# Edge sort and attention kernel: eight sort chunks in place of seven, clearing transfers spread out, z rows of 66 words, the score's constant added per edge, ee on GpSimd

### What is the reference?

```python
h   = relu(layernorm(x))
agg = segment_sum(edge_attr_64, src)                  # 64 words of each edge to its source node
x   = x + relu(concat(h, agg) @ W1 + b1) @ W2 + b2
h   = relu(layernorm(x))
z   = h @ W_fc.T
ex  = edge_attr_2 @ W_edge.T
# a constant of the whole graph, from second and third moments of z over all edges:
mk(k, s) = signed_root_k(mean((z[s] - mean(z[s])) ** k))      # s = src, dst; k = 2, 3
a   = z[src] @ blk0 + z[dst] @ blk3 + ex @ w_e + sum(mk(k, s) @ Wm[k].T @ blk)
w   = segment_softmax(leaky_relu(a), dst)
out = x + segment_sum(w * (z[src] + ex @ W_e2n.T), dst)
```

### Which lines change?

Six parts:

1. `MS` goes from (16, 30, 40, 38, 32, 24, 16) to (8, 20, 34, 38, 34, 26, 20, 16). Chunks begin at macros 0, 8, 28, 62, 100, 134, 160, 180, and groups are 41, 65, 93, 101, 93, 77, 65, 57, in all 592.
2. Clearing: buffer 1's four transfers come at ACT's macros 1, 3, 5, 7, buffer 2's at 12, 16, 20, 24, one at a time (`FILLS`); before, all four stood together at macro 1 and at macro 20. The floor fill's nine transfers move to macros 28 to 44, one at every second. A one-element activation stands ahead of the wait for the first rank product.
3. `z_dram` has rows of 66 words. Whole rows of `z_sb` are stored; its column 65 is set to 1.0 by one POOL memset after the last layer's products (`s_one`), and gathers bring 66 words. The memsets of `zg` go.
4. `z_out` copies column 65 of the product into `t_sb` and columns 0 to 64 into `z_sb`; `t_sb` is stored without c; DVE adds `c_sb` to each edge's score in the loop, in a three-operand instruction where there was a two-operand one.
5. The means stay in PSUM, in bank 1, and `differences` reads them there; the copy into `sums` goes.
6. `ee` is made by POOL, after its last scatter, with two `tensor_scalar`, one `tensor_tensor` and a memset; DVE's three instructions go.

```diff
-MS = (16, 30, 40, 38, 32, 24, 16)
+MS = (8, 20, 34, 38, 34, 26, 20, 16)
-BUF = (0, 1, 2, 1, 2, 1, 2)
+BUF = (0, 1, 2, 1, 2, 1, 2, 1)
+FILLS = {m: (b, (k,)) for b, first, gap in ((1, 1, 2), (2, A0[1] + 4, 4)) for k in range(4) for m in (first + k * gap,)}
...
             sp.wait_ge(s_tst, 144)
+            sp.wait_ge(s_one, 1)
             for c in range(NB // CZ):
                 sp.wait_ge(s_z, c + 1)
                 sp.dma_start(z_dram.rearrange("(p b) c -> p b c", p=P)[:, c * CZ:(c + 1) * CZ, :],
-                             z_sb[:, c * CZ:(c + 1) * CZ, 0:ZW]).then_inc(s_zst, 16)
-            sp.wait_ge(s_t, 1)
+                             z_sb[:, c * CZ:(c + 1) * CZ, :]).then_inc(s_zst, 16)
...
-            pool.wait_ge(s_add, GRP * G0[NCH])
-            for s in range(SL):
-                chain(g_.memset(zg[:, s, :, ZW:ZW + 1], 1.0))
+            pool.wait_ge(s_e2, 16 * (NM // 2 + 1))
+            pool.wait_ge(s_col, NM)
+            pool.wait_ge(s_dp, NM)
+            pool.wait_ge(s_prep_sb, 1)
+            ee_2 = zg_flat[:, NT:2 * NT]
+            chain(g_.tensor_scalar(ee_2, e2_sb[:, :, 1], q_sb[:, 1:2], None, ALU.mult))
+            chain(g_.tensor_scalar(ee_sb[:, :], e2_sb[:, :, 0], q_sb[:, 0:1], None, ALU.mult))
+            chain(g_.tensor_tensor(ee_sb[:, :], ee_sb[:, :], ee_2, ALU.add))
+            chain(g_.memset(ee_sb[0:DUP, (NM - 1) * G:NT], OFF))
+            pool.wait_ge(s_o, NC)
+            g_.memset(z_sb[:, :, ZW:ZW + 1], 1.0).then_inc(s_one, 1)
...
-                            out=zg[:, s, g, 0:ZW], out_offset=None, in_=z_dram[:, :],
+                            out=zg[:, s, g, 0:ZW + 1], out_offset=None, in_=z_dram[:, :],
...
+            a_.activation(f_e[:, 0:1], ones_f[:, 0:1], ACT.Copy)
             act.wait_ge(s_split, 1)
             for m in range(NM):
-                if m == 1:
-                    zero_fill(1)
-                if m == A0[1] + 4:
-                    zero_fill(2)
+                if m in FILLS:
+                    zero_fill(*FILLS[m])
...
+                if m == A0[2]:
+                    act.wait_ge(s_tabi, 1)
+                if m % 2 == 0 and 0 <= m - A0[2] < 18:
+                    floor_fill((m - A0[2]) // 2)
...
-            dve.wait_ge(s_idx, NM)
-            dve.wait_ge(s_col, NM)
-            dve.wait_ge(s_e2, 16 * (NM // 2 + 1))
-            ch(v_.tensor_scalar(ee_sb[:, :], e2_sb[:, :, 0], q_sb[:, 0:1], None, ALU.mult))
-            ch(v_.scalar_tensor_tensor(out=ee_sb[:, :], in0=e2_sb[:, :, 1], scalar=q_sb[:, 1:2], in1=ee_sb[:, :],
-                                       op0=ALU.mult, op1=ALU.add))
-            ch(v_.memset(ee_sb[0:DUP, (NM - 1) * G:NT], OFF))
...
-                    ins = v_.tensor_copy(z_sb[:, at:at + n, :],
-                                         banks[2 + k][:, 0:n * (D + 2)].rearrange("p (b f) -> p b f", b=n))
+                    zs = banks[2 + k][:, 0:n * (D + 2)].rearrange("p (b f) -> p b f", b=n)
+                    v_.tensor_copy(z_sb[:, at:at + n, 0:ZW], zs[:, :, 0:ZW])
+                    ins = v_.tensor_copy(t_sb[:, at:at + n], zs[:, :, D + 1])
...
-            ch(v_.tensor_copy(sums.rearrange("p a d -> p (a d)"), banks[5][:, 0:2 * D]))
+            sums = banks[1][:, 0:2 * D].rearrange("p (a d) -> p a d", a=2)
...
-            v_.tensor_scalar(t_sb[:, :], z_sb[:, :, D + 1], c_sb[:, 0:1], None, ALU.add).then_inc(s_t, 1)
...
-                v_.tensor_tensor(f_s[:, q % 2, :], zg[:, q % SL, :, D], ee_sb[:, bass.ds(col, G)], ALU.add)
+                v_.scalar_tensor_tensor(out=f_s[:, q % 2, :], in0=zg[:, q % SL, :, D], scalar=c_sb[:, 0:1],
+                                        in1=ee_sb[:, bass.ds(col, G)], op0=ALU.add, op1=ALU.add)
```

More of the change, by code:

```diff
@@ L96, in gnn_kernel @@
         sorted_dram = [nc.dram_tensor(f"sorted_dram{b}", (TILES[b] * P, EW), F32, kind="Internal").ap() for b in range(3)]
-        z_dram = nc.dram_tensor("z_dram", (NPAD, ZW), F32, kind="Internal").ap()
+        z_dram = nc.dram_tensor("z_dram", (NPAD, D + 2), F32, kind="Internal").ap()
         t_dram = nc.dram_tensor("t_dram", (1, NROWS), F32, kind="Internal").ap()
@@ L191, in gnn_kernel @@
         tmp_m2 = sb("tmp_m2", [P, NM])
-        sums = sb("sums", [P, 2, D])
         mom = sb("mom", [P, 4, D])
@@ L314, in gnn_kernel @@
         s_root = sem("s_root")
-        s_t = sem("s_t")
         s_tst = sem("s_tst")
@@ L366, in gnn_kernel @@
         s_res = sem("s_res")
+        s_one = sem("s_one")
         s_out = sem("s_out")
@@ L605, in _, with zero_fill @@
             load_rows(act, dst, 1, s_dst)
-            def zero_fill(b):
+            def zero_fill(b, quarters):
                 view = sorted_dram[b].rearrange("(p r) c -> p (r c)", p=P)
@@ L611, in zero_fill @@
                 n = min(k for k in range(1, w + 1) if w % k == 0 and w // k <= G * P)
-                for k in range(4):
+                for k in quarters:
                     act.dma_start(view[:, k * w:(k + 1) * w].rearrange("p (r c) -> p r c", r=n),
@@ L617, in _ @@
             act.wait_ge(s_zrow, 1)
-            zero_fill(0)
+            zero_fill(0, range(4))
             with nc.allow_non_contiguous_dma(reason="small transposed weights"):
@@ L630, in _, with floor_fill @@
             act.dma_start(wm_sb[:, 1, :], W_m2).then_inc(s_w, 16)
-            act.wait_ge(s_tabi, 1)
-            view = tab_dram.rearrange("(p r) c -> p (r c)", p=P)
-            for h in range(9):
+            def floor_fill(h):
+                view = tab_dram.rearrange("(p r) c -> p (r c)", p=P)
                 act.dma_start(view[:, h * floor_w:(h + 1) * floor_w],
@@ L1043, in _ @@
             for a in range(2):
-                ins = t_.matmul(banks[5][:, a * D:(a + 1) * D], ident[0:2, a:a + 1].to_broadcast([2, P]),
+                ins = t_.matmul(banks[1][:, a * D:(a + 1) * D], ident[0:2, a:a + 1].to_broadcast([2, P]),
                                 mabs[0:2, 0, :], start=True, stop=True)
@@ L1653, in _ @@
                         dve.wait_ge(s_zg[s], it * (16 * G) + 16 * G)
-                        cm(v_.tensor_tensor(s_sb[:, :], zg[:, s, :, D], ee_sb[:, bass.ds(col, G)], ALU.add))
+                        cm(v_.scalar_tensor_tensor(out=s_sb[:, :], in0=zg[:, s, :, D], scalar=c_sb[:, 0:1],
+                                                   in1=ee_sb[:, bass.ds(col, G)], op0=ALU.add, op1=ALU.add))
                         cm(v_.tensor_scalar(zg[:, s, :, ZW + 1:RW], e2_sb[:, bass.ds(col, G), :], 0.0, None, ALU.add))
```

### What does the profiler show before the change?

How to read it: one execution, slowest core, us unless ns; L and a number is a source line. 1 busy time by engine, 2 the same in 40 slices (tenths; PEclk the granted TensorE clock), 3 DMA queues, 4 the chain that set the end, 5 groups by cost and what they waited for, 6 DMA issues and landing times.

```text
span 4372.8 us, 59009 instructions
## 1 busy us (share of the span) xinstructions
PE 2328.2 (53%) x12234; PEld 1894.1 (43%) x12235; DVE 2996.3 (69%) x9228; ACT 2104.8 (48%) x8934; POOL 3021.7 (69%) x3168
## 2 busy tenths in 40 slices
PE   3436666657777887879987333333333333333332
PEld 1125445545665675768877232222222222222222
DVE  6726655566667777878765777767777677777776
ACT  1648777777777777742032333333333333333332
POOL 2767777777777777777203777777777777777774
PEclk7556555555555556655578555555555555555555
DMA  9263333334443444445315222222222221112212
GB/s 291 52 190 77 82 79 86 82 78 95 95 95 83 101 101 96 106 99 110 75 20 41 36 37 36 36 35 36 36 35 36 35 35 35 36 36 35 36 35 81
DMA packets 727228, 308.45 MB, mean 71 GB/s; under 512 B 660868, under 2 KB 660996, under 8 KB 726793
## 3 DMA queue, kind: packets, MB, share of 16 engines
q1 hardware_dynamic: 610093, 156.83, 18.8%
q0 software_dynamic: 100352, 105.37, 10.8%
q10 hardware_dynamic: 16476, 43.13, 3.0%
HBM read 202.21 MB, written 102.65 MB: 70 GB/s over the span
## 4 chain that ended last, share of the span: by engine, by line
POOL 47%; issue 19%; PE 12%; DVE 8%; DMA 6%; ACT 5%; ACTq 2%; DVEq 1%; SPq 1%; POOLq 0%
POOL zg L596 28%; POOL sorted_dram L569 19%; PE half_banks L907 7%; DMA z_sb<-sorted_dram 4%; ACT half_banks L767 1%; DVE work L1232 1%; ACT z_sb L645 1%; DMA sorted_dram<-ea_sb,idx 1%; PE half_banks L1054 1%; ACTq L613 1%; ACT ohp L661 1%; ACT ohj L663 1%; DVE half_banks L1562 1%; DVE work L1592 1%; DVE half_banks L1559 1%
## 5 line engine op out<-in xcount | busy, mean ns | idle before, releaser
L569 POOL DMA_INDIRECT sorted_dram<-ea_sb,idx x1568 | 1523.7, 972 | 563.4 <-issue 466.1
L596 POOL DMA_INDIRECT zg<-z_dram,idx x1568 | 1489.2, 950 | 607.3 <-issue 606.1
L907 PE MATMUL half_banks<-z_sb,zg 128*128 128x65 f32 x4536 | 1013.1, 403 | 433.4 <-DVE work L1232 403.8
L907 PEld LDWEIGHTS half_banks<-z_sb,zg 128*128 128x128 f32 x4536 | 961.4, 313 | 604.7 <-DVE zg L1245 595.1
L767 ACT ACTIVATE half_banks<-half_banks,f_s 128x80 f32<-128x80 f32 x1568 | 358.6, 316 | 776.6 <-DVE half_banks L1562 776.6
L1065 PE MATMUL low_banks<-ident,f_top 128*80 128x128 f32 x196 | 85.2, 435 | 1063.8 <-DVE f_top L1595 1063.8
L645 ACT ACTIVATE z_sb<-z_sb 128x98 f32<-128x98 f32 x1568 | 420.3, 270 | 462.8 <-DVE z_sb L1169 402.5
L1232 DVE TENSOR_TENSOR work<-work,half_banks 128x65 f32 x2268 | 490.7, 216 | 141.6 <-PE half_banks L907 65.2
L661 ACT ACTIVATE ohp<-trow,zg 128x128 bf16<-128x128 f32 x1568 | 476.7, 386 | 163.9 <-PE half_banks L885 155.6
L1065 PEld LDWEIGHTS low_banks<-ident,f_top 128*80 128x80 f32 x196 | 27.9, 142 | 1101.8 <-DVE f_top L1595 1101.8
L1245 DVE TENSOR_TENSOR zg<-half_banks,away 128x256 f32<-128x256 f32 x1134 | 472.7, 418 | 2.0 <-issue 1.0
(11 more groups left out here) (277 smaller groups left out, 3289.1 us busy)
## 6 DMA issues: line engine op xcount, KB each, us to landing
z_sb<-sorted_dram SPq DMA_DIRECT2D x567, 132.0 KB
ea_sb<-in_edge_attr_dram SPq DMA_DIRECT2D x195, 256.0 KB
sorted_dram<-ea_sb,idx POOLq DMA_INDIRECT x1568
zg<-z_dram,idx POOLq DMA_INDIRECT x1568, 2.4
sorted_dram<-big_b ACTq DMA_DIRECT2D x4, 3465.0 KB, 32.2
sorted_dram<-big_b ACTq DMA_DIRECT2D x4, 3333.0 KB, 30.8
f_t<-t_dram SPq DMA_DIRECT2D x196, 40.0 KB, 2.9
sorted_dram<-big_b ACTq DMA_DIRECT2D x4, 1881.0 KB, 22.7
```

The costliest lines, as they stand in the source:

```text
L569: g_.indirect_dma_start(out=sorted_dram[BUF[c]][:, :], out_offset=bass.IndirectOffsetOnAxis(ap=idx[:, m % 4, g:g + 1], axis=0), in_=ea_sb[ ...
L596: g_.indirect_dma_start(out=zg[:, s, g, 0:ZW], out_offset=None, in_=z_dram[:, :], in_offset=bass.IndirectOffsetOnAxis(ap=idx[:, s, g:g + 1 ...
L907: ins = t_.matmul(banks[4 + n % 2][:, u * AW:(u + 1) * AW], oh_step[:, n % 2, u, :], es_sb[:, n % 4, u, 0:AW], start=True, stop=True)
```

### What were the times without the change?

| | before |
|---|---|
| median of 3 runs | 4373.44 us |
| profiled execution, its own time | 4374.66 us |
| its span | 4372.8 us |
| first scatter starts | 61.20 us |
| tail, from about | 2107 us |
| `ee` begins | 2223.05 us |
| first gather starts | 2354.89 us |

### Did it help?

The edit saved 1.5% of the run time.

The changed kernel takes 4306.74 us, median of 4 runs (4304.48 to 4307.85), against 4373.88 for the kernel before beside it: ratio 0.9847, 95% interval 0.983 to 0.9864. The forecast was 4315 (4298 to 4342), faster. Against the profiled execution before, the span falls from 4372.8 to 4304.4 us.

A forecast was written before the change was run, and what follows sets the result against it. POOL's scatters and gathers, issued without a break, bound the kernel; gains come where POOL waits. Terms sum to -58.6 us from 4374.66: 4316.1 by profile, 4315 as a median, range 4298 to 4342.

The forecast's parts named there:

- First scatter: Start of the kernel: eight fewer macros to count (-7.6 us) and ACT free sooner (-2.3), in all -9.9 us.
- Clearing: Early sort loop: buffer 1's transfers no longer block ACT, -16.4 us; buffer 2's no longer delay sorted rows, -18.6 us.
- Late waits: Last chunk of the sort loop: fewer groups per macro shorten POOL's waits, -5.5 us, bounds 0 and -7.1.
- Crowd on DVE: Macros 3 to 6: counts and bases crowd DVE, leaving macro 5 no slack, +3 us, bounds 0 and +15.
- Rival 1: Waits of macros 1 and 21 only moved; half of 35 us comes back, 4332 us; chance 0.14.
- ee on GpSimd: Tail: DVE's instructions leave the path, -3.0 us; POOL's three get in DVE's way, +5 us, bounds 0 and 18.
- Rival 3: Tail: POOL's ee holds DVE for all its time, +13 us over the term, 4328 us; chance 0.08.
- z's way out: Last copy of z to first gather: whole-row stores land sooner, -15.1 us, bounds -13.1 and -17.5.
- The two copies and the moved sums: Release to last copy of z: extra copy of column 65 +0.5 us, copy into sums gone -0.3, together +0.2.
- Gathers beside the moments: Start of the gathers: all four cubes hold gathers, differences none, +1.7 us, bounds -9 and +12.
- Wider gathers: Attention loop: gathers of 66 words instead of 65 cost 0, upper bound +34 us.
- rivals 2 and 5: Gathers: 66 words cost 11 to 22 ns more, chance 0.10; each grows by more than 0.037 us, slower, chance 0.02.

The follow-up runs named there:

- the control: The kernel before, run once more unchanged: 4384.88 us, ratio 1.0001 to the runs of before beside it.
- the two variants: Changed kernel with POOL's ee held back until the last group is added, 4304.78 us; with POOL's three ee instructions cut into eight pieces each, 4301.34 us.
- the control's profile: Profile of the changed kernel run once more unchanged: 4307.59 us, ratio 0.9829 to the kernel before.

### Why was the prediction right?

- **First scatter** (-9.9, measured -15.8): the steps named were too few. The counts gave 7.6 and ACT's late start 2.3, but POOL's earlier start gave DVE some 6 us more at the head (rank 0 at 40.79 where 54.36 - 7.6 = 46.8 was reckoned; before, DVE waited 5.05 us there for POOL). That start is a side effect of `ee` on POOL, as one small instruction does the same. Its worth is nearer 4 us: rank 0 moves by 3.7 with the instruction in the kernel before, and the first scatter by 3.8 with it in the changed one. The other 2 belong to the first profile of the kernel before, in which POOL began at 14.31 us, and at 12.59 in the control. The reason given for ACT's 2.3 was half of it: the smaller clearing of chunk 0's buffer freed ACT too, and beside it moving the floor transfers is worth only 0.6 to 1.1 us.
- **Clearing** (-16.4 and -18.6, measured -35.0 in the waits at macros 1, 21 and 22): right, for the reason given. Putting it back costs 31 us. But buffer 2's transfers delay loads as before, in four waits of 7.4 to 12.5 us that POOL does not feel; the forecast expected none over 10.
- **Late waits** (-5.5, bounds 0 and -7.1): -8.0, all of it; the table of chunks brings it. It is beyond the bound because 1.5 us were a gap on POOL ahead of 2087.8 us that the profile puts to "issue", so that the earlier trace rows does not hold it.
- **Crowd on DVE** (+3): it came as reckoned and cost nothing. Macro 5 was ready 61.3 us after the first scatter (60.8 in the forecast), but POOL was later than reckoned: it came to it after 63.5 us and not 60.1, without a wait, its first scatters being long. So 2.2 us of slack were left, and the loop without its waits grew by 0.5 us. Rival 1 needed 17. The 25 more groups cost nothing that shows, PE being busy 1428 of 2003 us in the loop.
- **ee on GpSimd** (+5 and -3, measured +1.6 together): the mechanism was right, the sum in part luck. POOL's part is dearer than taken: without it the tail would be 114.7 to 114.9 (the two variants), so it costs 6.6; the step mis-sized is that of +5. DVE's three instructions cost 3.3 (118.1 less 114.8). The other 1.7 us, between the tail of 119.8 before and 118.1 with `ee` on DVE, no term had and no run explains; two profiles of the changed kernel differ by 1.3 there. Rival 3's price of 18 was not reached, as POOL's three took 12.1 us and not 21.
- **z's way out** (-15.1): -15.9, store landing in 2.6 us where 4.0 was taken. The two copies and the moved sums: +0.7.
- **Gathers beside the moments** (+1.7): +2.6. The four long ones are 9.9 us over the usual 0.94 in place of 9.3, as all four cubes now hold a gather and no difference does; the two cubes back to back hold one each (3.52 and 3.03), not one for up to 6. 1.7 us is the wait for a slot at 2364.9. The cover was said to fail by 2.5 at most; in the control's profile it fails by 3.0. The wait of 10.48 us for `f_t` is gone, as said, but no run puts c back into t alone, so what part 4 is worth is not shown. And the gather in the earlier trace rows was misread: it ends 0.8 us behind the difference beside it, not with it.
- **Wider gathers** (0): 0.6 ns a gather, 0.9 us in all, the long ones included; rivals 2 and 5 fall.

The rule that the prediction took from the Trainium skill, "SBUF — State Buffer", section "Who interferes with whom", is borne out with DVE as the loser: `away`, with two SBUF inputs, waited 2.2 to 3.0 us for POOL. It would have given 18 us by the forecast's wrong length of POOL's instructions; with their measured 12.1 us, the three waits are 7.7 us together and the tail lost 6.6. With POOL's DMAs as the loser, that section of the Trainium skill says that in a probe `tensor_copy` stalled them and `tensor_tensor` did not. Here the measurement decides otherwise: beside a cube, a `tensor_tensor` with both inputs in SBUF, a gather took 3.0 to 4.0 us, and beside a difference with one operand in PSUM 0.94 to 0.95. The prediction also left out that the Trainium skill's rule for instructions with one SBUF input excepts modes that use both ports; whether the copies at the end of this document ran in one, no trace shows.

The sum fell 9.8 us short of the profile. Of this, some 6 are POOL's start, 2.5 the late waits, 2.5 the crowd that cost nothing and 1.2 the store and the tail, less 2.3 in the copies of z, the gathers and behind them. The range held the time, but the largest part of the miss, POOL's start, was in none of the terms that its lower end was drawn from.

### What carries over to other kernels?

When one engine issues without a break, ask of each stretch which engine lets it begin, and sum the idle time between the stretches: here all of the 68 us came from time in which POOL had nothing to issue, none from a shorter scatter or gather. Large transfers that delay loads need not go: issued one at a time they made waits short enough to stay hidden, worth 31 us here. Long instructions on GpSimd beside a loop of short ones on VectorE should be cut into pieces (6.7 us of the tail here), and large VectorE operations beside GpSimd's DMAs should take one operand from PSUM (7 us here). A part that seems worth nothing can hide two effects of opposite sign, which only a table of stretches shows.

### What was not expected of the hardware?

- An ordinary POOL instruction behind the two reductions over partitions waits 6.9 to 7.8 us (ten profiles), and in kernels that have one POOL's first such instruction comes at 2.5 us of the execution, not at 12 to 14 (eleven profiles with one, three without: 12.59, 12.81 and 14.31). What is done in that time the profile does not name.
- In the kernel with `ee` behind the tail, three of DVE's copies from SBUF to SBUF, with one input each, took 3.87, 4.48 and 3.66 us beside POOL's three instructions, where the changed kernel has 0.25 and 0.42: a copy is held as `away` is. The first:

```profile
2164.57 3.87 DVE L1431 COPY cnt_sb<-work 128x98 f32<-128x98 f32 x1 [0.76 <-DVE work L1243]
```

- The kernel before takes 10 to 11 us more on chips 13 and 2 than in the first runs, the changed one 1 us more on chip 2: strided stores of z landed in 16.6 us in the first profile, in 18.7 and 18.6 on the two chips.
